# Convolution taps, transpose evictions and output-scale products of a hybrid layer are rearranged

**Profile.** The page is one execution under the profiler, slowest core; times in us unless marked ns, Lnnn a source line. Parts: engine busy times, 40 slices in busy tenths (PEclk is TensorE's granted clock), DMA queues, the critical chain, the costliest instruction groups (busy, mean ns, idle before and its releaser), DMA issues.

```text
span 4627.8 us, 57765 instructions; the slowest of 8 cores (4600.6 to 4627.8 us)
## 1 busy us (share of the span) xinstructions
PE 4122.1 (89%) x21180; PEld 1899.9 (41%) x21180; DVE 1771.7 (38%) x2791; ACT 879.3 (19%) x1074; POOL 167.3 (4%) x321
## 2 busy tenths in 40 slices
PE   2388888879999999979999999999868979999999
PEld 0044444434444444434444444434334434444444
DVE  3455655543333333550022223354454532222232
ACT  0122222231221211440000000000005431111110
POOL 0000000000000000000000000000000000000000
PEclk9998888888999999989999999999988989999999
DMA  2022232241444444774444445767756453444442
GB/s 75 16 89 75 83 94 78 76 91 42 105 111 112 112 112 112 220 222 78 75 76 73 76 75 98 156 167 155 173 158 184 147 133 90 114 113 113 114 107 79
DMA packets 216698, 506.87 MB, mean 110 GB/s; under 512 B 25031, under 2 KB 25160, under 8 KB 214248
## 3 DMA queue, kind: packets, MB, share of 16 engines
q1 hardware_dynamic: 172120, 343.51, 23.5%
q0 software_dynamic: 44304, 159.67, 21.0%
HBM read 528.37 MB, written 134.36 MB: 143 GB/s over the span
## 4 chain that ended last, share of the span: by engine, by line
PE 77%; DVE 10%; DMA 7%; issue 4%; ACT 1%; SPq 1%; DVEq 0%; ACTq 0%; POOLq 0%
PE PB L1269 35%; PE PB L1328 17%; PE PB L1416 9%; PE PB L1231 8%; DMA rch<-r_scr 4%; PE PB L1181 2%; PE PB L1213 2%; DVE st L907 1%; DVE xb L936 1%; PE PB L1257 1%; PE PB L1432 1%; DMA rq<-r_scr 1%; DVE xb L939 1%; DMA ring<-wffn_pk 1%; DVE PB L1002 1%
## 5 line engine op out<-in xcount | busy, mean ns | idle before, releaser
L1269 PE MATMUL PB<-ring,act 128*128 128x512 bf16 x8192 | 1836.3, 385 | 37.4 <-ACT osc L686 36.3
L1269 PEld LDWEIGHTS PB<-ring,act 128*128 128x128 bf16 x8192 | 796.7, 99 | 1019.3 <-issue 110.0
L1328 PE MATMUL PB<-act,wa 128*128 128x512 bf16 x3584 | 781.8, 380 | 3.4 <-DVE act L1014 3.4
L1231 PE MATMUL PB<-ttoep,lnT 128*128 128x512 bf16 (+3 forms) x2304 | 538.7, 397 | 13.2 <-DVE xb L936 11.9
L1328 PEld LDWEIGHTS PB<-act,wa 128*128 128x128 bf16 x3584 | 351.2, 98 | 427.8 <-issue 7.3
L1002 DVE TENSOR_TENSOR PB<-PB,osc 128x512 f32<-128x512 f32 x256 | 179.2, 700 | 772.3 <-PE PB L1269 724.3
L1416 PE MATMUL PB<-ring,act 128*128 128x512 bf16 x2048 | 455.1, 382 | 6.4 <-DVE rch L1091 6.3
L686 ACT CAST osc<-PB 128x512 bf16<-128x512 f32 x256 | 132.4, 597 | 1259.1 <-PE PB L1257 1259.0
L1231 PEld LDWEIGHTS PB<-ttoep,lnT 128*128 128x128 bf16 x2304 | 234.3, 105 | 310.2 <-issue 109.9
L1181 PE MATMUL PB<-ident_sb,lnb 128*128 128x128 bf16 x2048 | 165.4, 238 | 162.8 <-DVE act L923 92.2
L1416 PEld LDWEIGHTS PB<-ring,act 128*128 128x128 bf16 x2048 | 198.2, 98 | 242.5 <-issue 13.8
(11 more groups left out here) (160 smaller groups left out, 1814.8 us busy)
## 6 DMA issues: line engine op xcount, KB each, us to landing
rch<-r_scr SPq DMA_DIRECT2D x384, 256.0 KB, 3.7
ring<-wffn_pk POOLq DMA_DIRECT2D x128, 512.0 KB, 8.6
r_scr<-rch SPq DMA_DIRECT2D x256, 256.0 KB, 2.6
rq<-r_scr SPq DMA_DIRECT2D x128, 512.0 KB, 4.5
wa<-wqkv_pk POOLq DMA_DIRECT2D x112, 512.0 KB, 5.3
xb<-x_in SPq DMA_DIRECT2D x16, 2048.0 KB, 11.2
r_scr<-xb SPq DMA_DIRECT2D x128, 256.0 KB, 2.0
ring<-wproj_pk POOLq DMA_DIRECT2D x64, 512.0 KB, 9.3
```

The lines of the kernel that those rows point to most:

```text
L1231: mm = e.matmul(bank[:, poff:poff + w], g.lnT[i % 2][:, J * 128:(J + 1) * 128], g.ttoep[:, roff:roff + w], start=(J == 0), stop=(J == 4 * ...
L1269: mm = e.matmul(PB[b][:], z[:, c * 128:(c + 1) * 128], g.ring[k][:, cc * 512:(cc + 1) * 512], start=(c == 0), stop=(c == CH - 1))
L1328: mm = e.matmul(PB[(2 * h + hp) % 6][:], g.wa[k][:, cc * 128:(cc + 1) * 128], mov, start=(c == 0), stop=(c == CH - 1))
```

**Starting point.**

| what | before |
|---|---|
| time, median of 3 | 4615.01 us (4612.53 to 5087.38) |
| profiled execution | 4629.3 us; span 4627.8 us on the slowest core |
| TensorE matmuls busy | 4122.1 us, 89% of the span |
| VectorE / ScalarE / GpSimd busy | 38% / 19% / 4% |
| convolution matmuls | 538.7 us |
| FFN matmuls (both FFNs) | 1836.3 us |

**Computes.**

```python
    # S4: taps K from Lambda, p, q, Ct, B and step, then a causal convolution of each row
    g = 2.0 / step * ((1.0 - Omega) / (1.0 + Omega))
    denom = g[:, None] - Lambda[None, :]
    cauchy = lambda v: (v[None, :] / denom).sum(-1)
    at_roots = c * (k00 - k01 * (1.0 / (1.0 + k11)) * k10)
    K = jnp.fft.ifft(at_roots, L).real
    y = jnp.fft.irfft(jnp.fft.rfft(u, n=n) * jnp.fft.rfft(K, n=n), n=n)[..., :L]
    return y + D[0] * u
    # FFN: 8 experts give a scale per input column and per output column
    routing = jax.nn.softmax(xf @ gate_w.T, axis=1)
    in_scale = routing @ in_channel_scale
    out_scale = routing @ out_channel_scale
    out = xf * in_scale @ ste_sign(weight).T * out_scale + bias
    # the layer
    x = x + S4(_layernorm(x)); x = x + FFN(_layernorm(x))
    x = x + ATT(_layernorm(x)); x = x + FFN(_layernorm(x))
```

**Modification.** Four things change. The taps are computed on 128 partitions in four passes that have tiles of their own, stay on the chip until the finished taps go through HBM, and are laid into the Toeplitz tile by that one read; the reversal moves into ScalarE's write of the normalised rows (blocks of 128 columns written backwards). All transpose evictions of the convolution stage go to ScalarE, and the transposes, logits, statistics of the next rows and waits are placed anew among the eight groups. The output scales of the running 512 columns are kept in four copies, on partitions 0, 32, 64 and 96, loaded per group of columns. The products of a unit's row tiles each read another copy, after one wait for all their banks.

```diff
-    g.ocs4 = at("ocs4", S + 3072, [128, 1024], BF16)
+    g.ocs4 = [at(f"ocs4_{k}", S + 3072 + 1024 * k, [128, 512], BF16) for k in range(2)]
...
 def sync_prog(e, g):
...
-    stored = 0
-    for hf in range(4):
-        e.wait_ge(g.k_dve, 1 + 4 * hf)
-        e.dma_start(out=g.kg_dre[:], in_=g.cn["om_re"].ap()[:, hf * HL:(hf + 1) * HL]).then_inc(g.k_om, 16)
-        e.dma_start(out=g.kg_dim[:], in_=g.cn["om_im"].ap()[:, hf * HL:(hf + 1) * HL]).then_inc(g.k_om, 16)
...
-    e.wait_ge(g.k_st, stored)
-    for i, nm in enumerate(["k00re", "k01re", "k10re", "k11re", "k00im", "k01im", "k10im", "k11im"]):
-        e.dma_start(out=kg(g, nm), in_=bass.AP(g.kk_scr, i * L, [[64, 64], [1, 64]])).then_inc(g.k_ld, 16)
+    e.dma_start(out=g.col[:, 2:3], in_=bass.AP(g.ls_in, 0, [[0, 128], [1, 1]])).then_inc(g.k_sc, 16)
...
+    for k in range(4):
+        e.dma_start(out=g.kdre[k][:], in_=g.cn["om_re"].ap()[:, k * 512:(k + 1) * 512]).then_inc(g.k_om[k], 16)
+        e.dma_start(out=g.kdim[k][:], in_=g.cn["om_im"].ap()[:, k * 512:(k + 1) * 512]).then_inc(g.k_om[k], 16)
+    load_x(0)
...
+    e.wait_ge(g.k_kmat, 1)
+    e.dma_start(out=bass.AP(g.kpad, 127, [[128, 32], [1, 128]]), in_=g.kmat[:]).then_inc(g.k_pad, 16)
     e.wait_ge(g.k_pad, 32)
-    e.dma_start(out=g.hank.ap()[:, 0:D].rearrange("q (d f) -> q d f", d=CH),
+    e.dma_start(out=g.ttoep.ap().rearrange("q (d f) -> q d f", d=CH),
                 in_=bass.AP(g.kpad, 0, [[1, 128], [128, CH], [1, 128]])).then_inc(g.k_hank, 16)
...
 def pool_prog(e, g):
+    def load_ocs(k):
+        e.dma_start(out=g.ocs4[k % 2][:], in_=g.ocs_pk.ap()[k % 8]).then_inc(g.s_oc[k % 2], 16)
+
     e.dma_start(out=g.gate_sb[:], in_=g.gate_pk.ap()).then_inc(g.s_ldp, 16)
     for q in range(4):
         e.dma_start(out=g.ics4[32 * q:32 * q + 8, :], in_=g.ics.ap()[:, q * 1024:(q + 1) * 1024]).then_inc(g.s_ldp, 16)
-        e.dma_start(out=g.ocs4[32 * q:32 * q + 8, :], in_=g.ocs.ap()[:, q * 1024:(q + 1) * 1024]).then_inc(g.s_ldp, 16)
-
+    for k in range(4):
+        e.wait_ge(g.k_rec, k + 1)
+        e.tensor_mul(g.kdim[k][:], g.kdim[k][:], g.ksq[k][:]).then_inc(g.k_ivi, 1)
+
+    load_ocs(0)
+    load_ocs(1)
...
+        if n >= RING and fg == 1 and fo < 6:
+            e.wait_ge(g.s_osc, 16 * (fo + 1))
+            load_ocs(fo + 2)
...
 def act_prog(e, g):
...
-    for hf in range(4):
-        e.wait_ge(g.k_dve, 1 + 4 * hf + 1)
-        e.activation(g.kg_t[:], g.kg_dre[:], AF.Square).then_inc(g.k_act, 1)
-    e.wait_ge(g.k_pe, 3 + 8 + 2)
-    e.copy(g.kmat_bf[:], PB[6][0:64, 0:64]).then_inc(g.k_act, 1)
-    for i in range(8):
-        e.wait_ge(g.k_pe, 13 + i + 1)
-        e.copy(g.ttoep[:, i * 512:(i + 1) * 512], PB[4 + i % 2][:]).then_inc(g.k_toep, 1)
+    e.activation(g.kv[:, 9:10], g.kv[:, 0:1], AF.Copy, scale=-1.0).then_inc(g.s_a, 1)
...
+    for k in range(4):
+        e.wait_ge(g.k_om[k], 32)
+        e.activation(g.ksq[k][:], g.kdre[k][:], AF.Square, bias=g.kv[:, 9:10], scale=g.col[:, 3:4]).then_inc(g.k_sq, 1)
+        e.activation(g.ksi[k][:], g.kdim[k][:], AF.Square, bias=g.kv[:, 10:11], scale=g.col[:, 3:4]).then_inc(g.k_sq, 1)
+        e.wait_ge(g.k_sq, 2 * k + 2)
+        e.activation(g.kdre[k][:], g.kdre[k][:], AF.Identity, bias=g.kv[:, 9:10], scale=g.col[:, 3:4]).then_inc(g.k_den, 1)
+        e.activation(g.kdim[k][:], g.kdim[k][:], AF.Identity, bias=g.kv[:, 10:11], scale=g.col[:, 3:4]).then_inc(g.k_den, 1)
+    e.wait_ge(g.k_pe, 6)
+    e.copy(g.kmat[:], PB[2][0:32, 0:128]).then_inc(g.k_kmat, 1)
 
...
+    def norm_half(i, o, src, v, h):
+        if v:
+            e.wait_ge(g.s_tp, 4 * (v - 1) + 2 * h + 2)
+        cols = slice(h * 2048, (h + 1) * 2048)
+        e.activation(reversed_blocks(g, h), g.xb[xbuf(i)].ap()[:, cols].rearrange("p (a b) -> p a b", a=16), AF.Identity,
+                     bias=src[:, o + 4:o + 5], scale=src[:, o + 3:o + 4]).then_inc(g.s_ln, 1)
+
     ln1(0)
-    for b in (1, 3):
+    for b in range(4):
         evict_t(0, b, g.lnT[0])
     for i in range(NI):
+        v1 = ln1_event(i + 1)
         if i >= 1:
             ln2(i - 1)
             if i - 1 >= 14:
                 e.wait_ge(g.s_rs[2], 128 * 5)
-            for b in (1, 3):
+            for b in (0, 1):
                 evict_t(ln2_event(i - 1), b, g.act[i - 1])
         if i < 15:
-            ln1(i + 1)
+            o = 8 * ((i + 1) % 2)
+            rstd(g.s_var1, i + 2, o, g.col1, (g.s_rd, i + 2))
+            norm_half(i + 1, o, g.col1, v1, 0)
+        if i >= 1:
+            for b in (2, 3):
+                evict_t(ln2_event(i - 1), b, g.act[i - 1])
+        if i < 15:
+            norm_half(i + 1, o, g.col1, v1, 1)
         if i >= 1:
             route_exp(i - 1)
-            route_copy(i - 1, i - 1)
         if i < 15:
             if i >= 1:
                 e.wait_ge(g.s_cv, 8 * i)
-            for b in (1, 3):
-                evict_t(ln1_event(i + 1), b, g.lnT[(i + 1) % 2])
+            for b in (0, 1):
+                evict_t(v1, b, g.lnT[(i + 1) % 2])
+        if i >= 1:
+            route_copy(i - 1, i - 1)
+        if i < 15:
+            for b in (2, 3):
+                evict_t(v1, b, g.lnT[(i + 1) % 2])
     ln2(15)
...
-        step(e.reciprocal(g.kg_t[:], g.kg_t[:]))
...
+    for k in range(4):
+        e.wait_ge(g.k_sq, 2 * k + 2)
+        step(e.tensor_add(g.ksq[k][:], g.ksq[k][:], g.ksi[k][:]))
+        e.wait_ge(g.k_den, 2 * k + 2)
+        e.reciprocal(g.ksq[k][:], g.ksq[k][:]).then_inc(g.k_rec, 1)
+        e.wait_ge(g.k_rec, k + 1)
+        e.tensor_mul(g.kdre[k][:], g.kdre[k][:], g.ksq[k][:]).then_inc(g.k_ivr, 1)
...
     x_stats(0, 0, 8)
-    for b in (0, 2):
-        evict_t(0, b, g.lnT[0])
     x_stats(1, 0, 8)
     for i in range(NI):
         for og in range(NOG):
             conv_epilogue(i, og)
-            if og in (2, 3) and 1 <= i < 15:
-                x_stats(i + 1, 4 * (og - 2), 4 * (og - 1))
...
-                    if i - 1 >= 14:
-                        e.wait_ge(g.s_rs[2], 128 * 5)
-                    evict_t(ln2_event(i - 1), 0, z)
-                if og == 4:
-                    evict_t(ln2_event(i - 1), 2, z)
-                if og == 5:
-                    route_max(i - 1)
-            if og == 6 and i < 15:
-                if i >= 1:
-                    e.wait_ge(g.s_cv, 8 * i)
-                for b in (0, 2):
-                    evict_t(ln1_event(i + 1), b, g.lnT[(i + 1) % 2])
+            if og == 7:
+                aggregate(i, 8 * i, g.s_b1, n_b1.n, g.s_var2)
+            if og == 6 and i >= 1:
+                route_max(i - 1)
             if og >= 4 and i >= 2:
                 for gi in (2 * og - 8, 2 * og - 7):
                     in_scale(i - 2, g.act[i - 2], gi, in_bank(i - 2, gi))
-            if og == 5 and i >= 1:
+            if og == 6 and i >= 1:
                 route_norm(i - 1)
-        aggregate(i, 8 * i, g.s_b1, n_b1.n, g.s_var2)
+            if og >= 6 and i + 2 < NI:
+                x_stats(i + 2, 4 * (og - 6), 4 * (og - 5))
...
 def pe_prog(e, g):
     PB = g.PB
...
-    for hf in range(4):
-        e.wait_ge(g.k_dve, 1 + 4 * hf + 2)
...
-            sl = slice(jc * 512, (jc + 1) * 512)
-            e.matmul(PB[4][0:4, :], g.kgv[:, 2:6], g.kg_dre[:, sl], start=True, stop=False)
-            e.matmul(PB[4][0:4, :], g.kgv[:, 10:14], g.kg_dim[:, sl], start=False, stop=True)
-            e.matmul(PB[5][0:4, :], g.kgv[:, 6:10], g.kg_dre[:, sl], start=True, stop=False)
-            e.matmul(PB[5][0:4, :], g.kgv[:, 2:6], g.kg_dim[:, sl], start=False, stop=True).then_inc(g.k_pe, 1)
...
-    e.wait_ge(g.k_hank, 16)
-    for i in range(8):
-        if i >= 2:
-            e.wait_ge(g.k_toep, i - 1)
-        e.matmul(PB[4 + i % 2][:], g.prev_sb[:], g.hank[:, i * 512:(i + 1) * 512],
-                 start=True, stop=True).then_inc(g.k_pe, 1)
-    e.wait_ge(g.k_toep, 8)
...
+    for k in range(4):
+        e.wait_ge(g.k_ivr, k + 1)
+        e.wait_ge(g.k_ivi, k + 1)
+        for u in range(4):
+            q = 4 * k + u
+            cols = slice(128 * u, 128 * u + 128)
+            e.matmul(PB[2][:, 16 * q:16 * q + 16], g.kdre[k][:, cols], g.kva[:], start=True, stop=False)
+            mm = e.matmul(PB[2][:, 16 * q:16 * q + 16], g.kdim[k][:, cols], g.kvb[:], start=False, stop=True)
+    mm.then_inc(g.k_pe, 1)
...
     transposes_x(0, range(4))
+    e.wait_ge(g.k_hank, 16)
+    e.wait_ge(g.k_kmat, 1)
     for i in range(NI):
-        evicted(ln1_event(i))
         for og in range(NOG):
             n = 8 * i + og
+            if og % 2 == 0:
+                e.wait_ge(g.s_te[(og // 2) % 2], 2 * ln1_event(i) + og // 4 + 1)
             if n >= 3:
                 e.wait_ge(g.s_ce, n - 2)
             bank = PB[CONVB[n % 3]]
...
             mm.then_inc(g.s_cv, 1)
             if i >= 1:
                 v = ln2_event(i - 1)
-                if og == 3:
+                if og == 4:
                     transposes_x(v, (0, 1))
-                if og == 4:
+                if og == 5:
                     transposes_x(v, (2, 3))
```

(178 more changed lines are left out.)

177 lines of the change are left out of this document (43 added, 134 removed).

**After the run.** Faster: a run takes 7.2% less time than it did.

The changed kernel is faster: the ratio to the kernel before is 0.9285, with a 95% interval of 0.9141 to 0.943. Its profiled execution took 4286.27 us, another 4311.11 us, against 4612.53, 4615.01 and 4661.06 us before. (The plain median of its four runs, 4463.15 us, is higher because it also counts executions in which the cores of one die ran at a lower clock throughout; the ratio leaves those out.)

What follows compares the result with a forecast made beforehand. TensorE was taken to bound the FFN stretch, but not the start or the convolution, where the change acts most. Terms summed as 4615 - 150 (taps) - 150 (convolution) - 25 (output scales) = 4290 us, range 4200 to 4375.

Steps and rivals of the forecast that it cites:

- Taps: Before the first convolution matmul: four reciprocals cost 13 us instead of 26, passes stop waiting for loads and stores; minus 150 us.
- Convolution: Convolution stretch: most TensorE gaps close, clock rises halfway towards 0.98; tile takes about 41 us, 15 tiles give minus 150 us.
- Output scales: Output-scale products: four quadrants wholly together would save 40 us; part hidden or lost waiting, so minus 25 us.
- The way to the other side: Convolution tiles: ScalarE's longer list of norms and evictions becomes the new wait, 10 us more per tile, giving 4590 us.

**Why the prediction was right, and where it wasn't.**

The prediction was 4290 us (4200 to 4375 us), in three terms: 150 us from the taps, 150 us from the convolution, 25 us from the output scales. The kernel took 4286 to 4311 us. The two large terms had the right size, the convolution's for the reason that was given, the taps' only in part for it; the third can't be seen.

The main cause of the gain is twofold and nearly equal. The first convolution matmul starts at 65 us instead of 227 us, because the passes of the taps are shorter and overlap: one follows the other after 6.0 us instead of 38.5 us, 97 of the 162 us. And the convolution stage takes 626 us instead of 779 us, because TensorE no longer waits for evictions that stood behind other work in VectorE's list.

Taps (predicted: first convolution matmul at 75 us, because reciprocals on twice the partitions halve and passes stop waiting for loads and stores). The start came at 65 us, 162 us earlier. The reciprocal took 3.36 us instead of 6.55 us, as forecast, but that is 13 us for four of them. With the loads alone put in sequence again a pass takes 11.9 us instead of 6.0 us, and the first matmul comes only 17 to 26 us later. The prediction put down 150 us without adding them up, and these two causes carry less than 40 us of them, so that the size came out is in part luck. A pass took 38.5 us before, and in its chain of waits 17.4 us of these are TensorE's products and the evictions behind them, which the prediction doesn't name. Now they no longer stand between one pass and the next. About 25 us more come from an earlier first reciprocal, and 40 us from a shorter way behind the last one, of which the prediction names only the last reload, 5.8 us; these shares are read from the chains and were not tried one by one.

Convolution (predicted: 41 us a tile instead of 51.2 us, as most of the 8.5 us of idle time goes and the clock rises halfway). A tile took 40.6 us: idle time fell from 8.3 to 3.2 us, and the busy time of the same matmuls from 42.8 to 37.4 us, at a granted clock of 0.96 instead of 0.83. The clock thus rose further than halfway to the 0.98 of the FFN (0.91), and more idle time was left than the 1.6 us that 41 us leave at such a clock (42.7 us of busy time at 0.84 are 39.4 us at 0.91); the two misses offset each other. The forecast's reason, transposes that wait for a bank until VectorE has finished its statistics, was tested by moving the statistics alone: the wait for that eviction, 77 us in the stage, vanished, though the moved statistics opened a new wait of 45 us, 3 to 4 us at each tile's start, and a tile took 45.3 to 46.8 us. Which part of the change cures it isn't unique. ScalarE's evictions at the old places give 38.7 us a tile, VectorE's evictions at the new places 41.0 us, both together 40.6 us. The changed kernel thus pays about 2 us a tile for the new places: the statistics now stand between one tile's last epilogue and the next tile's first, and TensorE waits 3.2 us there, against 0.8 us with ScalarE's evictions at the old places. The Trainium skill, in "PSUM — Partial Sum Buffer", section "Engine vs sequencer instructions", calls the queues of VectorE and ScalarE strictly first in, first out. The trace agrees: an eviction of 0.69 us kept TensorE waiting 5.4 us, the statistics ahead of it.

Output scales (predicted: 25 of 40 us, the rest hidden or lost in waiting for the last bank). This is the step that failed, in its size. The four products do run side by side: a group takes 0.39 us instead of 1.03 us, and 1.03 us again with all of them on one quadrant (reading the same copy), so 41 us of TensorE's time go. But with this part alone the kernel took 1.0001 times its time (0.9959 to 1.0043), which leaves room for some 19 us and not for 25. The trace shows what takes most of the gain back. All four products now wait for the last bank, where each waited for its own, and TensorE's wait for VectorE ahead of them rose from 5.7 us to 16.2 us in the changed kernel and 26.1 us with this part alone; the FFN's own matmuls were 9 to 11 us longer busy in these two. Slow products don't shorten the wait: with all of them on one quadrant it was 30.7 us. Whether the one wait or the loads of the copies, which run beside the loads of VectorE's inputs, lengthened it wasn't tried separately. The profile of the changed kernel is 27 us shorter behind the convolution, close to the 25 us forecast, but that is no proof of it: two more profiles of the same program there are 46 and 56 us longer than this one. The Trainium skill gives 3.07 times for four row tiles of 512 columns ("TensorE: Matmul & The Clock Gate", section "Measured speedup vs the span model"). From the start of the group to the start of the next matmul the trace has 0.97 us on one quadrant and 0.33 us on four, 2.9 times, which agrees for the group and says nothing of the kernel.

The way to the other side, ScalarE's longer list becoming the new wait, didn't come: ScalarE is busy 17.9 of 40.6 us a tile, and the only wait of TensorE that the trace lists in the convolution stage of the changed kernel is for VectorE's epilogue (44.8 us). With all evictions on ScalarE at the old places it did have to wait for them, some 30 times in the stage, 1.2 us at most.

**What to carry to other kernels.**

When a busy engine waits for a short instruction of another, read what stands ahead of it in that engine's program. Here moving the evictions alone removed the long waits, moving the work ahead of them alone removed the longest one, and doing both opened a wait elsewhere. Idle gaps of several us on TensorE cost twice, as idle time and as clock behind them: in a tile here 5.1 us of idle time went, and 5.4 us of busy time with it. Faster products that must wait together for the last of their banks gave no gain that could be measured here; time such a part alone before counting on it.

**What the runs showed of the hardware.**

A few us of idle time more or less ahead of TensorE's work decided here how much clock a tile lost, which was not expected. Timelines of TensorE, with the idle time before an instruction in brackets; first the kernel before, then the changed kernel, then the kernel with ScalarE's evictions at the old places:

```profile
530.30 1.87 PE L1181 MATMUL PB<-ident_sb,lnb 128*128 128x128 bf16 x16 [5.44 <-DVE act L923]
532.10 1.03 PE L1213 MATMUL PB<-routT,ics 8*128 8x128 bf16 x8
533.06 7.34 PE L1231 MATMUL PB<-ttoep,lnT 128*128 128x512 bf16 x24
...
550.62 1.16 PE L1181 MATMUL PB<-ident_sb,lnb 128*128 128x128 bf16 x16 [2.10 <-DVE lnT L923]
...
552.67 9.50 PE L1231 MATMUL PB<-ttoep,lnT 128*128 128x512 bf16 x32
```

```profile
180.58 8.98 PE L1201 MATMUL PB<-ttoep,lnT 128*128 128x512 bf16 x36 [3.21 <-DVE xb L932]
189.40 1.06 PE L1148 MATMUL PB<-ident_sb,lnb 128*128 128x128 bf16 x16
...
190.94 5.03 PE L1201 MATMUL PB<-ttoep,lnT 128*128 128x512 bf16 x24
```

```profile
556.84 0.61 PE L1166 MATMUL PB<-ident_sb,lnb 128*128 128x128 bf16 x8 [0.80 <-ACT lnT L644]
557.75 0.61 PE L1166 MATMUL PB<-ident_sb,lnb 128*128 128x128 bf16 x8 [0.31 <-ACT lnT L644]
558.29 0.62 PE L1198 MATMUL PB<-routT,ics 8*128 8x128 bf16 x8
558.84 6.76 PE L1216 MATMUL PB<-ttoep,lnT 128*128 128x512 bf16 x32
```

Behind 5.44 us of idle time the 16 transposes take 1.87 us instead of 1.06 us, at a granted clock of 0.50 (1.2 GHz) up to 533.10 us, and the 24 matmuls after them 7.34 us instead of 5.03 us, at 0.67 in the mean; from 540.20 us on the clock is 1.00 again (2.4 GHz). Behind 2.10 us the clock fell only towards the end of the 16 transposes (1.16 us), and the 32 matmuls took 9.50 us instead of 6.76 us, at 0.70. Behind 3.21 us in the changed kernel the first 36 matmuls ran at 0.81, and all that followed in the tile at 1.00. Gaps of 0.8 us and less, several in a tile, left the clock at 1.00, and idle time of 2.5 us a tile in such pieces was the cheaper one: 38.7 us a tile against 40.6 us with one gap of 3.2 us.
